# Graph layer: late row blocks of the adjacency loaded whole and earlier, XW stored as soon as made

**Profiler page.** The page is one execution under the profiler, slowest core; times in us unless marked ns, Lnnn a source line. Parts: engine busy times, 40 slices in busy tenths (PEclk is TensorE's granted clock), DMA queues, the critical chain, the costliest instruction groups (busy, mean ns, idle before and its releaser), DMA issues.

```text
span 323.8 us, 6184 instructions
## 1 busy us (share of the span) xinstructions
PE 306.2 (95%) x2235; PEld 223.2 (69%) x2237; DVE 219.3 (68%) x326; ACT 185.4 (57%) x286; POOL 104.7 (32%) x111
## 2 busy tenths in 40 slices
PE   8999978773999998999999999999999999999996
PEld 4899965571633432566666666467777779999996
DVE  5779989950353469999999983799999887010101
ACT  1639987253621166999999951179999776000000
POOL 2010012237246567855888633435400000000000
PEclk9999999996999999999999999999999999999999
DMA  8999899999999757439989985100343366430112
GB/s 252 409 408 420 331 400 404 310 303 378 393 413 367 256 198 271 165 118 358 318 305 321 371 275 184 35 10 17 120 133 130 128 186 211 142 120 0 34 35 64
DMA packets 29611, 75.22 MB, mean 232 GB/s; under 512 B 6506, under 2 KB 13068, under 8 KB 28428
## 3 DMA queue, kind: packets, MB, share of 16 engines
q1 hardware_dynamic: 19588, 56.19, 47.7%
q0 software_dynamic: 9728, 18.37, 16.5%
q10 hardware_dynamic: 264, 0.26, 0.2%
HBM read 71.89 MB, written 19.15 MB: 281 GB/s over the span
## 4 chain that ended last, share of the span: by engine, by line
PE 87%; DMA 5%; DVE 4%; ACT 2%; issue 1%; DVEq 0%; POOLq 0%; ACTq 0%
PE ps L618 33%; PE ps L650 18%; PE ps L630 18%; PE ps L432 6%; PE ps L561 5%; DMA ring<-adj_t,slot_idx 2%; DMA adj_t<-den_now 2%; PE ps L449 2%; DVE big L1025 2%; ACT big L690 1%; PE ps L503 1%; PE ps L496 1%; PE ps L442 1%; PE ps L520 1%; PE ps L476 1%
## 5 line engine op out<-in xcount | busy, mean ns | idle before, releaser
L618 PE MATMUL ps<-ring,den_now 128*128 128x512 f32 x256 | 121.4, 606 | 8.1 <-DMA ring<-adj_t,slot_idx 6.2
L1025 DVE SCALAR_TENSOR_TENSOR big<-big,goes_on,ps 128x1024 f32 x64 | 81.7, 1277 | 45.1 <-PE ps L618 44.6
L394 POOL DMA_INDIRECT ring<-adj_t,slot_idx x64 | 76.6, 1197 | 71.1 <-PE ps L618 44.6
L618 PEld LDWEIGHTS ps<-ring,den_now 128*128 128x128 f32 x256 | 44.9, 192 | 55.4 <-issue 52.7
L630 PEld LDWEIGHTS ps<-table,big 128*128 128x128 f32 x512 | 61.7, 192 | 12.9 <-issue 12.7
L630 PE MATMUL ps<-table,big 128*128 128x128 f32 x512 | 62.2, 275 | 0.0
L650 PEld LDWEIGHTS ps<-row_bc,big 128*128 128x128 f32 x512 | 59.3, 192 | 2.9 <-issue 2.9
L650 PE MATMUL ps<-row_bc,big 128*128 128x128 f32 x512 | 60.6, 275 | 0.0
L768 ACT ACTIVATE den_now<-reg_w,slot_np,slot_gp 128x128 f32 x64 | 30.5, 487 | 27.9 <-PE ps L618 21.9
L782 ACT ACTIVATE reg_sq<-big 128x1024 f32<-128x1024 f32 x32 | 33.5, 1048 | 17.2 <-DVE big L1025 12.2
L1036 DVE SCALAR_TENSOR_TENSOR reg_n<-row_bc,w_inv,big 128x1024 f32<-128x1024 f32 x32 | 41.0, 1283 | 1.6
(11 more groups left out here) (185 smaller groups left out, 171.2 us busy)
## 6 DMA issues: line engine op xcount, KB each, us to landing
adj_t<-big SPq DMA_DIRECT2D x16, 1024.0 KB, 11.7
big<-adj_t SPq DMA_DIRECT2D x32, 512.0 KB, 4.8
big<-in_adj SPq DMA_DIRECT2D x12, 1024.0 KB, 13.7
ring<-in_adj SPq DMA_DIRECT2D x4, 1024.0 KB, 19.3
reg_w<-in_x SPq DMA_DIRECT2D x2, 512.0 KB, 4.6
ring<-adj_t,slot_idx POOLq DMA_INDIRECT x64, 5.5
xw_dram<-table SPq DMA_DIRECT2D x1, 1024.0 KB, 14.9
row_bc<-s_line_dram SPq DMA_DIRECT2D x1, 1024.0 KB, 17.7
```

Of the source, the lines that this page charges most:

```text
L394: nc.gpsimd.indirect_dma_start(out=half_slots[k], out_offset=None, in_=adj_t[h], in_offset=bass.IndirectOffsetOnAxis(ap=slot_idx[:, s:s + ...
L618: nc.tensor.matmul(ps[:, b + c, :], den_now[:, k, :], half_slots[k][:, c * CH:(c + 1) * CH], start=True, stop=True).then_inc(num_done, 1)
L1025: V.scalar_tensor_tensor(out=part, in0=part, scalar=goes_on[:, s:s + 1], in1=ps[:, b:b + HC, :].rearrange("p b n -> p (b n)"), op0=ALU.mul ...
```

**Old kernel.**

| | us |
|---|---|
| median of 3 runs | 324.26 (324.1 to 325.0) |
| the profiled execution | 325.61, span 323.8 |
| TensorE busy | 306.2 (95% of the span) |
| VectorE busy / ScalarE busy | 219.3 / 185.4 |
| chain of waits, by engine | PE 87%, DMA 5%, DVE 4%, ACT 2% |
| stores of adj_t from big, 1 MB each, median issue to landing | 11.7 |
| rows into big, 1 MB each, median | 13.7 |
| XW store / score broadcast, issue to landing | 14.9 / 17.7 |

**Computes.**

```python
h = relu(layernorm(x))                      # x: 2048 x 128, adj: 2048 x 2048, f32
XW = h @ W                                  # 2048 x 128
s_col = XW @ a[0, :f]; s_row = XW @ a[0, f:]
Z1 = leaky_relu(s_row[:, None] + s_col[None, :], negative_slope=0.01)
den = exp(Z1)
num = adj @ den
att = where(num != 0, den / num, 0)
out = x + adj @ (att @ XW)
```

**Patch.** Blocks 12 and 13 are loaded as whole rows, into `table` and `row_bc`, after the XW store has landed and ahead of half 0's stores, and are turned in place of two groups of warm-up matmuls. Blocks 14 and 15 are loaded whole into `reg_sq` and `row_bc` behind the first slot and turned behind slots 4 and 5. The broadcast of the score line waits for all turns. XW is stored from ScalarE's queue as soon as it is made. The exponentials come after block 11 instead of 9. Half 1's carries and stores shift by some slots, buffers move, and the copy of half 0's carries waits for the score line's store.

```diff
-    EXPS_AFTER = 9
+    EXPS_AFTER = 11
...
-    H1_TURN = {0: T - 2, 1: T - 1}
+    H1_TURN = {4: T - 2, 5: T - 1}
...
-    H1_CARRIES = {3 + k: (2 * k, 2 * k + 1) for k in range(T // 2)}
-    H1_CARRIES_AT = 11
+    H1_CARRIES = {7 + k: (2 * k, 2 * k + 1) for k in range(T // 2)}
+    H1_CARRIES_AT = 15
...
-        pick_row = row_bc[:, N // 4:3 * N // 4].bitcast(BF16).rearrange("p (t r) -> p t r", r=P)
+        late_rows = [table.rearrange("p t f -> p (t f)")[:, 0:N], row_bc[:, :], reg_sq[:, :], row_bc[:, :]]
+        pick_row = half_slots[HALF_RING - 1].bitcast(BF16).rearrange("p (t r) -> p t r", r=P)
...
-        s_line = row_bc[0:T, 0:P]
+        s_line = den_now[0:T, 7, :]
...
-                    sp.dma_start(big[:, :, r * P:(r + 1) * P], rows.rearrange("p (t k) -> p t k", k=P)).then_inc(
-                        ld_late[r % RING], 16)
+                    sp.dma_start(late_rows[r % RING], rows).then_inc(ld_late[r % RING], 16)
             for r in range(T - RING):
                 load_row(r)
+            sp.wait_ge(xw_stored, 16)
+            sp.wait_ge(nat_ok, 2)
+            for r in range(T - RING, T - 2):
+                load_row(r)
...
             for k in range(PIECES):
                 store_piece(0, k)
-            for r in range(T - RING, T):
-                load_row(r)
...
-            sp.wait_ge(xw_sb, XW_BANKS)
-            sp.dma_start(xw_dram.rearrange("(t p) f -> p t f", p=P), table[:, :, 0:FO]).then_inc(xw_stored, 16)
+            sp.wait_ge(num_done, 1)
+            for r in range(T - 2, T):
+                load_row(r)
             sp.wait_ge(s_stored, 16)
+            sp.wait_ge(adj_turned, T * C)
             sp.dma_start(row_bc[:, :], s_line_dram.broadcast_to((P, N))).then_inc(row_loaded, 16)
...
-                sp.wait_ge(num_done, (3 * k + 4) * HC)
+                sp.wait_ge(num_done, (2 * k + 8) * HC)
                 store_piece(1, k)
...
+                if g == HALF_RING - 1:
+                    pool.wait_ge(pick_s_done, 1)
...
-            keep_warm(2, 7)
+            turn_adj(T - 4)
+            pe.wait_ge(shift_ok, 2)
             pe.wait_ge(bound_in_ok, 1)
             nc.tensor.matmul(ps[:, 1, 0:T], ones[:], bound_in, start=True, stop=True).then_inc(bound_done, 1)
-            keep_warm(2, 8)
+            turn_adj(T - 3)
...
-            turn_adj(T - 4)
             pe.wait_ge(carry_sb_ok, 1)
...
-            turn_adj(T - 3)
             pe.wait_ge(w_line_ok, 1)
...
             act.wait_ge(xw_sb, XW_BANKS)
+            act.dma_start(xw_dram.rearrange("(t p) f -> p t f", p=P), table[:, :, 0:FO]).then_inc(xw_stored, 16)
             copy_turned(1)
...
                 act.wait_ge(carry_done, h + 1)
+                if h == 0:
+                    act.wait_ge(s_stored, 16)
```

More of the change, by code:

```diff
@@ L224, in build_gnn @@
         PAD = T // 2
-        carry_sb = [den_now[:, 6:8, :].rearrange("p a b -> p (a b)"), reg_sq[:, 0:Q]]
+        carry_sb = [den_now[:, 6:8, :].rearrange("p a b -> p (a b)"), table.rearrange("p t f -> p (t f)")[:, T * FA - Q:T * FA]]
         att_sum = row_bc[:, :].rearrange("p (t f) -> p t f", f=P)
@@ L405, in _ @@
                     pool.wait_ge(xw_stored, 16)
+                    pool.wait_ge(adj_turned, (T - RING + 1) * C)
                     pool.wait_ge(node_sorted_ok, 1)
@@ L430, in turn_group @@
                     else:
-                        tile = big[:, t, r * P:(r + 1) * P]
+                        tile = late_rows[r % RING][:, t * P:(t + 1) * P]
                     last = nc.tensor.transpose(ps[:, C + g, k * P:(k + 1) * P], tile, ident[:])
@@ L729, in row_exponentials @@
                                      bias=shift[:, 1:2]).then_inc(row_exp_ok, 1)
-            for r in range(4, T - RING):
+            for r in range(4, T - 2):
                 copy_turned(r)
@@ L788, in _ @@
             copy_w(0, 2)
-            copy_turned(T - 4)
             act.wait_ge(slot_s_ok, 1)
@@ L799, in _ @@
                 den(g)
-            copy_turned(T - 3)
             for g in range(G, DEN_LEAD):
@@ L813, in _ @@
                     store_carries(1, 6)
-                if g == T - 1:
-                    act.wait_ge(carry_stored[1], 16)
                 if g >= XW_LEAD and (g - XW_LEAD) % 2 == 0 and g < XW_LEAD + 2 * T:
@@ L973, in _ @@
             V.tensor_scalar(pick_node[:, :, S:2 * S], in_step, prow[:], None, ALU.mult).then_inc(pick_ok, 1)
+            dve.wait_ge(adj_turned, (T - RING) * C)
             V.tensor_tensor(pick_row, by_tile(place, P), by_block(iota_row, T), ALU.is_equal).then_inc(pick_ok, 1)
```

**After the run.** The edit cost 2.2% of the run time.

The changed kernel takes 331.69 us (median of 4 runs, 331.21 to 332.27); the kernel before, measured beside it, 324.27 us. The ratio is 1.0225, interval 1.0202 to 1.0248: slower by about 7.4 us. The profiled execution of after took 331.67 us with a span of 329.6 us, 5.8 us over the span of 323.8 before.

The account below looks back on a forecast made before the run. TensorE's wait for transfers before the first slot was taken as the bound: stores at 63 to 65 us, first slot at 72 to 73, 5 to 6 us gained, less 1 us for rows 14 and 15: 319.6 us (316 to 323.5).

Parts of the forecast that it names:

- What bounds the kernel there: Ahead of the first slot: TensorE waits for transfers, so the time moves by how much earlier that slot starts.
- 24 MB moved without a break at 400 GB/s, so that the stores land at 63 to 65 us: Queue before the first gather: about 12 MB moved at 32 us, the next 12 MB take 30 us.
- The dip that the forecast had filled: Transfers ahead of the stores: the drop to 331 GB/s was to be filled after the change.
- The wait of the carry copy for the score line: Behind the first half's stores: the copy now waits for the score line, so the carry store starts at about 65 us.
- Carry store in 3 us: Ahead of the first gather: carry store landed in an estimated 3 us, as nothing stands before it any more.
- Gather landed in 3 to 5 us: Just ahead of the first slot: gather issued at about 69 us, landed in 3 to 5 us against the median 5.5.
- Rows 14 and 15, 1 us taken off: Behind the first slot: these loads share engines with gathers and are wanted at slots 4 and 5; 1 us off the gain.
- The clock of 0.83 behind the idle stretch stays: TensorE after its wait for transfers: the clock of 0.83 was expected to stay as before.
- The way to the other side named in the forecast: Stores land late, first slot about as before, rows 14 and 15 stall slots 4 and 5 by 3 us: 327 us; slower 0.11.
- the three megabytes ahead of them: Queue ahead of the first half's stores: three megabytes now stand there, the reason given for stores landing late.

**Why the prediction was wrong.**

The forecast was a gain of about 5 us (319.6 us, 316 to 323.5); the kernel became 7.4 us slower. The terms: a slot is one step in which TensorE multiplies gathered rows; the first half's stores are eight transfers of 1 MB that the first gather needs in DRAM, together with the carry rows, a transfer of 128 KB; the score line is an 8 KB store issued behind the eight.

- **What bounds the kernel there: right.** The time moved with the start of the first slot. In the two profiles it went from 77.75 to 82.93 us, 5.2 of the 5.8 us between their spans, and the rest of the kernel stayed within 0.7 us (246.0 before, 246.7 after).
- **The step that failed: 24 MB moved without a break at 400 GB/s, so that the stores land at 63 to 65 us.** It took the queue to be fed all the time. The load of row block 12 waits for the XW store, and the stores stand behind that load in the same program. XW was issued at 17.94 us and landed at 40.97, so the stores began at 41.82 instead of 37.08, and the last of them and the score line landed at 71.1 and 71.3 us. The dip that the forecast had filled (331 GB/s in the slice from 32 to 40 us before) became deeper (311 and 272 GB/s). With rows 12 and 13 put into buffers that do not hang on XW, the same bytes were through and the score line landed at 66.06 us and the kernel was at 1.0035 of the time before instead of 1.0225.
- **A smaller mis-sizing in that step:** the 24 megabytes are 24 times 1.049 MB, 25.2 MB, which at 400 GB/s is 3 us more. The run without the XW wait shows what was left: 66.06 us where 63 to 65 were forecast.
- **The wait of the carry copy for the score line: seen, and taken for part of a gain.** The forecast let the carry store start about when the stores land, and so it was (71.1, copy at 71.37, store at 71.78). But the wait makes the carry store, which used to run inside the time of the transfers ahead of it, a piece of its own behind them: 3.32 us, then the gather. With that wait alone removed the carry store was issued at 61.24 and landed with the stores, at 71.44, the first slot came at 77.89, and the kernel went from 1.0225 of the time before to 1.0032.
- **Carry store in 3 us: right (3.32). Gather landed in 3 to 5 us: too short (6.76).** In the runs with one wait removed it was 5.38 and 6.67 us.
- **Rows 14 and 15, 1 us taken off: nothing measured.** TensorE was busy 48.00 of the 48 us from 83 to 131, in which they were loaded and turned.
- **The clock of 0.83 behind the idle stretch stays: nearly right.** It was 0.79 from 83 to 94 us. The first five slots took 11.34 us; at 1.72 us a slot, as later ones of the kernel run, they would have taken 8.6, so the lower level of 1.2 GHz cost about 2.7 us. In the kernel before, one slot of 3.75 us and a turn of 2.04 (against 1.75) were slow, about 2.3 us. What the forecast did not name is the stretch ahead of the first slot, 71.3 to 83 us, where the granted clock was 0.50 throughout. The turns of rows 12 and 13, which had kept TensorE busy while it waited, now lie earlier: from 62 to 72 us it was busy 7.90 us before and 2.39 after.
- **The way to the other side named in the forecast: its sign came true, its reason did not.** The stores landed late, but the three megabytes ahead of them were not the main reason: with the wait for XW removed the same megabytes were through at 66.06 us, and the first slot started at 77.60. The 3 us of stall at rows 14 and 15 in it did not come, and the first slot was 5.2 us later and not as before.

**The main cause** is two new waits in one chain ahead of the first gather: the first half's stores behind a row load that waits for the XW store, and the carry copy behind the score line, which itself lands after those stores. The changed kernel is at 1.0225 of the time before (interval 1.0202 to 1.0248). With the first wait alone taken away it is at 1.0035 (1.0014 to 1.0056), with the second alone at 1.0032 (1.0010 to 1.0054), with both at 0.9959 (0.9928 to 0.9990). The other parts of the change (whole rows, late rows 14 and 15, early XW, exponentials after row 11) are all in that last kernel, and together they make it about 1.3 us faster than before.

Why that last kernel gains so little from a first slot that starts 4.3 us earlier was not tested. Its profile has 1.6 us more behind the first slot than the one before, and a granted clock of 0.59 and then 0.84 from 71 to 83 us. The first slot took 3.75 us, TensorE stood 0.35 us, and the next four slots took 7.96 us instead of the 6.9 of four slots at 1.72. That is about 3.5 us lost against 2.3 in the kernel before, and fits a TensorE that was busy less ahead of its first slot (3.80 of the 10 us from 62 to 72, against 7.90), but no run isolates it.

Why XW needed 23.0 us was not tested by itself either. The counts of the queues in the kernel after (queue, kind: packets, MB, share) suggest it. The first two lines are of 18 to 38 us, the last two of 38 to 41 us:

```profile
q1 hardware_dynamic: 1465, 7.55, 91.6%
q10 hardware_dynamic: 1251, 0.64, 10.6%
...
q10 hardware_dynamic: 813, 0.41, 45.1%
q1 hardware_dynamic: 15, 0.08, 6.5%
```

XW goes in pieces of 512 bytes on ScalarE's queue (q10), each of which the profile counts as a packet; the packets of SyncE's queue (q1) hold 7.55 MB / 1465 = 5.2 KB on average. While both queues had work, they moved nearly the same number of packets, and so XW had only 0.64 of 8.2 MB. At that rate its megabyte would take 33 us, an estimate; it was through after 23.0 because SyncE's queue had run dry, and the remaining 0.41 MB went in 3 us. With the row wait removed, where SyncE's queue stayed full, XW took 34.2 us. The Trainium skill states in "DMA: Bandwidth & Descriptors", section "Queues, rings and completion order", that a DMA engine takes turns between the queues it has work for, and drains a whole packet of one, typically 9 to 17 descriptors, before it switches. The counts agree with such turns; how many of the pieces make up one turn no run here shows.

**What to carry to other kernels.**

A megabyte moved earlier can cost less by its bytes than by what waits for its landing (here the wait was worth 6.2 us): read first who waits for it, and what stands behind that waiter in the same program. A transfer in small packets on a second queue beside a full stream of large ones landed late here (23 to 34 us for 1 MB), so nothing urgent may hang on it. When a buffer is reused, look whether the new wait turns a small transfer that used to run beside the large ones into a step behind them.

**What the hardware showed that was not expected.**

The length of the XW store follows what the other queue has to move. It landed 23.0 us after its issue in the changed kernel, 34.2 us with the row wait removed, 29.7 us with both waits removed. Issued on SyncE's own queue at 68.88 us, where the stores were done, it took 10.4 us.

A queue of its own did not make the small carry store quick. With its wait for the score line removed it was issued on ScalarE's queue at 61.24 us, beside the stores; that queue moved nothing from 61 to 65 us and its last packets only in the microsecond before 71, as the stores ended. Turns between the queues do not explain the first four microseconds, and no run here does.

In the changed kernel one store's issue held SyncE 4.24 us (45.20), and the DMA engines moved 226 and 246 GB/s from 45.9 to 48.8 us, with 407 and 379 just before and 373, then 418, just after; with the row wait gone the slices from 32 to 57 us stand at 412 to 418 GB/s. What causes this hole stays open.
